# A gated cross-attention and mixture-of-experts kernel: the router's rows come back from memory by quarters and are turned by VectorE, the gate product moves to GpSimd, and first tiles and weight pieces get another order

## The chip, the cores and the metric

One core of one Trainium2 chip runs the whole kernel. The metric is the device time of one execution, in microseconds (us). TensorE is PE in the profile, VectorE is DVE, ScalarE is ACT, GpSimd is POOL; SP is the engine that issues most of the DMAs.

## The reference, cut to what matters

```python
# x: (8, 256, 512) = 2048 rows of 512; ctx the same shape; all float32
def attention(x, ctx):                    # 4 heads of 128, one Wh for Q, K and V
    Q, K, V = (einsum("bshd,hde->bshe", heads(t), Wh) for t in (x, ctx, ctx))
    scores = einsum("bshe,bthe->bhst", Q, K) / sqrt(128)
    A = maximum(abs((scores * decay_masks).sum(axis=0)), 1.0)   # summed over the batch
    O = einsum("hst,bthe->bshe", A, V)
    Y = (O - O.mean(-1)) / sqrt(O.var(-1) + 1e-3) * gamma + beta
    return relu(x @ wg) * Y @ wo

def feed_forward(x):                      # one shared expert and the best 2 of 8, H = 682
    shared = silu(x @ sw1.T) * (x @ sw3.T) @ sw2.T
    gates = top_2_normalised(softmax(x @ wr.T))
    return shared + sum_over_experts(gates * expert(x))

x = x + tanh(g_xattn) * attention(layernorm(x), ctx)
x = x + tanh(g_ffn) * feed_forward(layernorm(x))
```

## The kernel before, in words

The program is five hand-written instruction streams, one for each of TensorE, VectorE, ScalarE, GpSimd and SP, that meet only at semaphores (`wait_ge`, `then_inc`). An engine works through its stream in the order in which it is written, so an instruction that waits holds back all behind it. Every stream has two parts, from `attention` and from `route_and_feed_forward`. The 2048 rows are 16 tiles of 128 (`TILES`), each 512 wide. Large products are made in float32 by three products of halves: an operand is split into a high part (a rounded copy, mostly by ScalarE) and a low part (what the rounding lost, a subtraction by VectorE or GpSimd), and `PARTS` lists the three products.

**Attention, first loop.** It goes by chunks of four tiles. A list `plan` sets the order in which TensorE fills a ring of four PSUM banks: T (the normalised rows of a tile, transposed, `turn_xn`, L476), V (values, L487), Q (queries of a head, L494) and W (gates, `gates`, L501). ScalarE and VectorE empty them in that order: `turned_high` and `turned_low` split a transposed tile in two, `take_values` copies V. In the front, the plan starts with T0 V0 T1 T2 T3 V1, then the queries of chunk 0, then V2 V3. `keep_busy` (L531) gives TensorE matmuls of ones meanwhile.

**Attention, second loop,** `for t in range(TILES + 4)`, one row tile an iteration, in stages that lie one or more iterations apart. On TensorE: `mix(t)` (L524, the masked scores times V), the transposes of z for tile t-1 (L591; z is the product of the gate and Y), the product with `wo` for t-2 (L605), the transposes of the normalised rows of t-3 (L614, `xn_bank`), the router's logits of t-4 (L627); at t = 17 to 19 also the three spans of `up` of step 0. On VectorE: the new rows x2 of tile t-3 (L720) and their moments, the moments of `mix`'s result (L650, L651), Y (L730, L742), the low part of turned z (`ZT_lo`, L734), then the gate product, after which the transposes of z may start:

```python
dve.wait_ge(act_evac, by_act[("W", t)])
nc.vector.tensor_tensor(gate[:, t, :], gate[:, t, :], Y[:, :], ALU.mult).then_inc(z_ready, 1)
```

ScalarE normalises x2 into `xn` (two buffers), copies the transposed rows out of PSUM into `xn2T` (waiting for TensorE, L614) and the high part of turned z. GpSimd does the small arithmetic of a variance (`var_eps` L358, `rstd`, `shift`; its order is the list `turns`). SP stores `xn` to memory (`xn2_rows`) and loads the next rows of x back (`load_again`). Only tiles 0 and 1 are read back from `xn2_rows` here, by `load_quarters` on ScalarE's queue: four DMAs that bring a tile in as 32-row quarters beside each other, so that VectorE's StreamTranspose (`turn_quarters`, L124), which turns blocks of 32 by 32, gives the whole tile transposed.

In the same loop the shared expert's weights come in, cut in *pieces* of 512 columns: SP loads a piece into a ring of five places (`load_first`, after the store of tiles 2, 4, 6, 8), ScalarE makes its high part (`high_piece`, L136, at the iterations of `PIECE_AT`), VectorE its low part (`low_piece`, L147, an iteration later).

**Feed-forward,** steps s = 0 to 54, one tile of rows each: 9 tiles of the shared expert, 39 slots of sorted rows of the routed experts, then the other 7 shared tiles. TensorE does a step's `up` in three spans (`up_span`, L164, columns of both factors beside each other), turns the hidden rows (`turn_h`, L1053) and does the previous step's `down` (L1065). ScalarE does `silu` of a span (L1000), VectorE `mult(s, c)` of span c (L1149), `turn_x(s)` (rows of step s, StreamTranspose), and `x_low(s)` (L1164), on which `up` of step s waits (`x_lo`). In steps 0 to 3 VectorE also does the routing, in small operations written between these: `softmax_shift`, `probabilities`, `choose` (the two best experts), `weigh` (L1235 is in it), `sum_tiles`, `place_experts`, `find_slots`; TensorE adds two matmuls for the ranks at the end of step 1. `add_shared` (L1186) takes a step's result. The pieces of the first routed expert are split in steps 2 to 8: `TURNS` says after which step ScalarE makes which pieces' high parts; from piece 9 on GpSimd makes the low ones. Later experts' pieces are split by GpSimd alone (L880, L890).

Of the kernel before, what the change touches and what calls it, by code (L numbers as in the profile page):

```python
# [10 lines left out]
ALU = mybir.AluOpType  # L11
# [3 lines left out]
P = 128  # L15
# [5 lines left out]
E = 8  # L21
# [94 lines left out]
def load_quarters(act, io_rows, to, loaded):  # L116

    for b in range(QUARTERS):
        act.dma_start(to[b * Q:(b + 1) * Q, :].rearrange("t (a c) -> t a c", c=P),
                      io_rows[:, b * P:(b + 1) * P].rearrange("(a t) c -> t a c", t=Q)).then_inc(loaded, 16)  # L120
# [48 lines left out]
def attention(nc, io, keep, ctx):  # L169
# [33 lines left out]
    xn2T = sb("xn2T", [P, 2, KD, P], AT_XT)  # L203
# [4 lines left out]
    first_rows, first_turned = sb("first_rows", [P, D], AT_B + 55808), sb("first_turned", [P, D], AT_B + 57856)  # L208
# [4 lines left out]
    wr = sb("wr", [P, KD, E], AT_STATS + 1856)  # L213
# [8 lines left out]
    O_bank, zT_bank, wo_bank, xn_bank, logit_bank = banks[3:5], banks[0:2], (banks[2], banks[6]), banks[5], banks[7]  # L222
# [3 lines left out]
    ctx_in, first_half = [sem(f"ctx_in{q}") for q in range(2)], sem("first_half")  # L226
# [10 lines left out]
    xn2_ready, xn2_turned, xn2T_ready = sem("xn2_ready"), sem("xn2_turned"), keep["xn2T_ready"]  # L237
    xn2_out, pads_set = keep["xn2_out"], keep["pads_set"]
    first_in, first_done = sem("first_in"), sem("first_done")
# [35 lines left out]
    def sync(sp):  # L275
# [21 lines left out]

        def load_first(piece):
# [7 lines left out]
        for half, done in ((0, first_half), (1, ctx_in[0])):  # L306
            sp.dma_start(ctxT(0)[:, :, half * S:(half + 1) * S],
                         io["ctxT"].rearrange("(h p) n -> p h n", p=P)[:, :, half * S:(half + 1) * S]).then_inc(done, 16)
        sp.dma_start(wg_raw, io["wg"].rearrange("(k p) n -> p k n", p=P)).then_inc(wg_in, 16)
# [1200 lines left out]
```

## Time and profile before

| | |
|---|---|
| time, median of 3 runs | 844.2 us (842.9 to 845.3) |
| the profiled execution | 843.8 us |
| its span in the profile | 842.0 us |
| mean granted TensorE clock | 0.998 |
| TensorE busy | 831.3 us, 99% |
| VectorE busy | 660.6 us, 78% |
| GpSimd busy | 384.4 us, 46% |
| ScalarE busy | 260.1 us, 31% |
| DMA | 125.53 MB, mean 149 GB/s |

The span is the part of one execution that the hardware profiler covers; it is 1.8 us shorter than that execution's time. Engines run beside each other, so their busy times don't add up. A row of the timeline gives start, duration, engine, line, operation, what is written <- what is read, the shapes, and in brackets the idle time before and what ended it. A row of the windows gives the stretch, its length, the busy time of PE, PEld (weight loads), DVE, ACT and POOL, the granted TensorE clock (1.00 is full speed), the DMA engines' busy share and GB/s. The second loop of the attention lies between about 130 and 212 us of the span, the feed-forward behind it.

### The profile page before, as it was taken

The numbers are of one execution on the slowest core, as the hardware profiler recorded it, in microseconds if no ns is written. First come the engines' busy times: TensorE is split into PE (matmuls) and PEld (weight loads), VectorE is DVE, ScalarE is ACT, GpSimd is POOL, SyncE is SP. The second block draws the span as 40 slices with busy tenths as digits, with TensorE's granted clock in tenths as the row PEclk, the third lists the DMA queues.
The fourth block names the chain that finished last, engine by engine and source line by source line (L and its number), as shares of the span: only waits on it lengthen the run. The fifth ranks groups of instructions, "written<-read, shape, count | busy, mean of one in ns | idle before, by whom it ended". The sixth has DMA issues, their size and how long they took to land.

```text
span 842.0 us, 14656 instructions
## 1 busy us (share of the span) xinstructions
PE 831.3 (99%) x4226; PEld 730.1 (87%) x4226; DVE 660.6 (78%) x1484; ACT 260.1 (31%) x585; POOL 384.4 (46%) x472
## 2 busy tenths in 40 slices
PE   8999999999999899999999999999999999999998
PEld 7888888998888788888888888888888888888887
DVE  5453688887585788888888888888888889888885
ACT  5354423324523323222222222222222222222221
POOL 2211013232015639896771949596293690003470
PEclk9999999999999999999999999999999999999999
DMA  9992313322529835655451636455163341114483
GB/s 349 381 358 63 116 56 103 123 88 76 150 66 319 305 112 131 185 152 156 124 173 50 184 113 181 128 148 160 52 195 100 105 130 51 51 51 124 134 295 123
DMA packets 89336, 125.53 MB, mean 149 GB/s; under 512 B 10432, under 2 KB 41280, under 8 KB 89280
## 3 DMA queue, kind: packets, MB, share of 16 engines
q1 hardware_dynamic: 43840, 78.52, 30.6%
q10 hardware_dynamic: 40320, 29.44, 10.9%
q0 software_dynamic: 5120, 16.78, 5.8%
q8 instruction: 40, 0.66, 0.3%
q14 instruction: 16, 0.13, 0.1%
HBM read 87.48 MB, written 37.22 MB: 148 GB/s over the span
## 4 chain that ended last, share of the span: by engine, by line
PE 95%; DVE 3%; ACT 1%; issue 0%; POOL 0%; DVEq 0%; ACTq 0%; POOLq 0%
PE bank L164 48%; PE bank L1065 23%; PE bank L605 5%; PE bank L501 4%; PE pair L524 4%; PE bank L1068 2%; PE bank L510 1%; PE pair L501 1%; PE bank L627 1%; PE bank L487 1%; PE bank L494 1%; PE bank L614 1%; PE bank L591 1%; PE pair L1053 1%; PE pair L531 1%; DVE stats L650 1%
## 5 line engine op out<-in xcount | busy, mean ns | idle before, releaser
L164 PE MATMUL bank<-w,xT_hi 128*128 (+2 forms) x1320 | 299.4, 368 | 0.0
L1157 DVE STREAM_TRANSPOSE pair<-hid 32x192 f32<-32x192 f32 x720 | 280.0, 389 | 9.1
L164 PEld LDWEIGHTS bank<-w,xT_hi 128*128 128x128 f32 x1320 | 248.8, 188 | 23.8
L890 POOL TENSOR_TENSOR w<-places,w 128x512 fp32r<-128x512 f32 (+1 forms) x136 | 173.2, 1276 | 0.7
L1065 PE MATMUL bank<-w,hT_hi 128*128 (+1 forms) x540 | 170.3, 396 | 0.0
L164 PE MATMUL bank<-w,xT_lo 128*128 (+2 forms) x660 | 164.7, 371 | 0.1
L1000 ACT ACTIVATE hid<-bank 128x228 f32<-128x228 f32 x165 | 59.7, 362 | 313.4 <-DVE pair L1157 159.5
L164 PEld LDWEIGHTS bank<-w,xT_lo 128*128 128x128 f32 x660 | 123.4, 188 | 15.1 <-DVE xT_lo L1164 0.3
L880 POOL CAST w<-places 128x512 fp32r<-128x512 f32 (+1 forms) x128 | 76.4, 604 | 107.9 <-POOLq L926 107.6
L1065 PEld LDWEIGHTS bank<-w,hT_hi 128*128 128x128 f32 x540 | 102.1, 189 | 22.3
L1149 DVE TENSOR_TENSOR hid<-hid,bank 128x228 f32<-128x228 f32 x165 | 62.8, 382 | 68.3 <-ACT hid L1000 68.1
L1065 PE MATMUL bank<-w,hT_lo 128*128 (+1 forms) x270 | 106.7, 395 | 3.0 <-DVE hT_hi L1180 2.2
L937 POOL DMA_INDIRECT places<-routed_rows,slot x32 | 32.8, 1024 | 94.3 <-DMA routed_rows<-out_sb 74.5
L1065 PEld LDWEIGHTS bank<-w,hT_lo 128*128 128x128 f32 x270 | 51.3, 190 | 14.7 <-DVE hT_hi L1180 2.6
L984 ACT ACTIVATE out_sb<-bank 128x512 f32<-128x512 f32 x39 | 23.3, 599 | 115.5 <-PE bank L1068 115.5
L899 POOL DMA_INDIRECT slot_rows<-places,slot x32 | 31.7, 990 | 53.4 <-DVE slot L1277 36.5
L358 POOL TENSOR_SCALAR var_eps<-mv 128x1 f32<-128x1 f32 x32 | 7.7, 240 | 105.8 <-DVE mv L651 105.8
L361 POOL TENSOR_TENSOR rstd<-var_eps,neg_half 128x1 f32<-128x1 f32 x48 | 27.1, 564 | 56.6 <-DVE var_eps L657 53.1
L1177 DVE TENSOR_TENSOR hT_lo<-pair,hT_hi 128x640 fp32r<-128x640 f32 x54 | 44.5, 823 | 8.4 <-ACT hT_hi L964 8.0
L964 ACT ACTIVATE hT_hi<-pair 128x768 fp32r<-128x768 f32 x54 | 43.6, 808 | 0.0
L1164 DVE TENSOR_TENSOR xT_lo<-bank,xT_hi 128x512 fp32r<-128x512 f32 x54 | 37.3, 691 | 4.7
L124 DVE STREAM_TRANSPOSE bank<-xg 128x512 f32<-128x512 f32 x54 | 39.2, 725 | 1.7 <-DMA xg<-xn_rows 0.3
(177 smaller groups left out, 940.2 us busy)
## 6 DMA issues: line engine op xcount, KB each, us to landing
places<-in_w_up SPq DMA_DIRECT2D x100, 256.0 KB, 3.1
places<-in_w_down SPq DMA_DIRECT2D x60, 256.0 KB, 3.1
slot_rows<-zeros SPq DMA_DIRECT2D x13, 768.0 KB, 11.0
xg<-slot_rows ACTq DMA_DIRECT2D x156, 64.0 KB, 2.3
routed_rows<-out_sb ACTq DMA_DIRECT2D x39, 256.0 KB, 2.6
x_landing<-in_x SPq DMA_DIRECT2D x16, 256.0 KB, 8.5
places<-in_x SPq DMA_DIRECT2D x16, 256.0 KB, 2.9
xn_rows<-xn SPq DMA_DIRECT2D x16, 256.0 KB, 2.1
```

The costliest lines, as they stand in the source:

```text
L124: return nc.vector.transpose(to[:, :].rearrange("p (k a t) -> p a k t", k=KD, a=QUARTERS), rows[:, :].rearrange("p (a k d) -> p a k d", a= ...
L164: mm = nc.tensor.matmul(keep["banks"][c][:, 0:n], xT[a][:, k, :], moving, start=(g == 0 and k == 0), stop=(g == 2 and k == KD - 1))
L501: last = nc.tensor.matmul(bank_of(("W", i))[:, :], xnT[a][i // 4 % 2][:, k, columns(i)], wg[b][:, k, :], start=(g == 0 and k == 0), stop=( ...
L605: last = nc.tensor.matmul(wo_bank[i % 2][:, :], ZT[a][:, i % 2, k, :], wo[b][:, k, :], start=(g == 0 and k == 0), stop=(g == 2 and k == KD ...
L880: nc.gpsimd.tensor_copy(part(keep, 0, version % 2, piece), raw(keep, n)).then_inc(hi_split, 1)
L890: nc.gpsimd.tensor_tensor(part(keep, 1, version % 2, piece - 1), raw(keep, n), part(keep, 0, version % 2, piece - 1).bitcast(F32), ALU.sub ...
L964: nc.scalar.activation(hT_of(s)[0][:, :, :], hturn, ACT.Copy).then_inc(h_hi, 1)
L1000: nc.scalar.activation(hid[:, h0:h0 + n], up_bank[c][:, 0:n], ACT.Silu).then_inc(silu_done, 1)
L1065: nc.tensor.matmul(bank[:, :], (high, low)[a][:, j, :], moving(b, buf, DOWN_AT + j * D, D), start=(j == 0 and g == 0), stop=False)
L1149: nc.vector.tensor_tensor(u, u, up_bank[c][:, n:2 * n], ALU.mult).then_inc(h_done, 1)
L1157: last = nc.vector.transpose(hturn[b * Q:(b + 1) * Q, :, a * Q:(a + 1) * Q], hid[a * Q:(a + 1) * Q, HT:].rearrange("p (k n) -> p k n", n=P ...
L1177: nc.vector.tensor_tensor(hT_of(s)[1][:, :, :], hturn[:, 0:HC, :], hT_of(s)[0][:, 0:HC, :].bitcast(F32), ALU.subtract).then_inc(h_lo, 1)
```

## The change

- **Rows for the logits.** TensorE's transposes of the normalised rows (L614) and ScalarE's copies of them go. Instead SP, after the store of tile i+1, loads tile i back by quarters (`load_back`), all 16 tiles of them, and VectorE turns them (`turn_tile(t - 6)` in iteration t, the last two in the feed-forward). `xn2T`, two buffers, moves to the place of early `gate` tiles, so the first logits wait for the last gate. The logits of tile t-7 follow in iteration t, the last three in step 1. StreamTranspose leaves the columns in another order, so the host permutes `wrT` (`turned`). Tile 0's `xT` is taken from `xn2T`.
- **The gate product** goes from VectorE to GpSimd, at the end of a tile's turn in `turns`.
- **First tiles.** `plan` starts with T0 to T3; V0 to V3 come after the queries of chunk 0. ScalarE normalises tile 0 before it copies `ww_hi`. SP loads ctx's first chunk in one DMA after x's tile 3, then `wh` (before on ScalarE's queue), and `wg` after x's tiles 4 to 7.
- **Pieces.** The last pieces of the shared expert are loaded after the store of tiles 2, 4, 6, 9 (`LAST_FIRST`). Pieces 11 to 13 of the first routed expert move from step 5 to step 7.
- **Routing.** The reading of the logits, `softmax_shift`, `probabilities`, `choose` and `weigh` come later in VectorE's stream, the exponential goes into ScalarE's step 1, the matmuls of the ranks into step 2.

```diff
+LAST_FIRST = (2, 4, 6, 9)
-TURNS = {2: range(0, 3), 3: range(3, 6), 4: range(6, 9), 5: range(9, 14), 8: range(14, NP)}
+TURNS = {2: range(0, 3), 3: range(3, 6), 4: range(6, 9), 5: range(9, 11), 7: range(11, 14), 8: range(14, NP)}
...
+def turn_tile(nc, keep, dve, i):
+    dve.wait_ge(keep["quarters_in"][i % 2], 16 * QUARTERS * (i // 2 + 1))
+    if i >= 2:
+        dve.wait_ge(keep["logits_done"], i - 1)
+    turn_quarters(nc, keep["xn2T"][:, i % 2, :], keep["quarters"][:, i % 2, :]).then_inc(keep["xn2T_ready"], 1)
+
+def tile_logits(nc, keep, pe, i):
+    pe.wait_ge(keep["xn2T_ready"], i + 1)
+    for k in range(KD):
+        last = nc.tensor.matmul(keep["banks"][7][:, i * E:(i + 1) * E], keep["xn2T"][:, i % 2, k * P:(k + 1) * P],
+                                keep["wr"][:, k, :], start=(k == 0), stop=(k == KD - 1))
+    last.then_inc(keep["logits_done"], 1)
...
-    plan = [("T", 0), ("V", 0), ("T", 1), ("T", 2), ("T", 3), ("V", 1)]
+    plan = [("T", i) for i in range(4)]
     for c in range(CHUNKS):
         plan += [("Q", c, h) for h in range(HEADS)]
-        plan += [("V", 2), ("V", 3)] if c == 0 else []
+        plan += [("V", i) for i in range(4)] if c == 0 else []
...
+        def load_back(i):
+            if i == 0:
+                sp.wait_ge(at_ready, HEADS)
+            sp.wait_ge(xn2_out[i % 2], 16 * (i // 2 + 1))
+            if i >= 2:
+                sp.wait_ge(xn2T_ready, i - 1)
+            load_quarters(sp, io["xn2"][i * P:(i + 1) * P, :], quarters[:, i % 2, :], keep["quarters_in"][i % 2])
...
-            if i in (2, 4, 6, 8):
-                load_first(EARLY + RING + i // 2 - 1)
+            if i:
+                load_back(i - 1)
+            if i in LAST_FIRST:
+                load_first(EARLY + RING + LAST_FIRST.index(i))
+        load_back(TILES - 1)
...
+            else:
+                t = slot - TILES
+                pool.wait_ge(y_ready, t + 1)
+                pool.wait_ge(act_evac, by_act[("W", t)])
+                nc.gpsimd.tensor_tensor(gate[:, t, :], gate[:, t, :], Y[:, :], ALU.mult).then_inc(z_ready, 1)
...
-                for k in range(KD):
-                    last = nc.tensor.transpose(xn_bank[:, k * P:(k + 1) * P],
-                                               xn[:, i % 2, k * P:(k + 1) * P], ident[:, :])
-                last.then_inc(xn2_turned, 1)
...
+            i = t - 7
+            if 0 <= i:
+                if i == 0:
+                    pe.wait_ge(act_evac, len(by_act))
+                    pe.wait_ge(wr_in, 16)
+                tile_logits(nc, keep, pe, i)
...
-        dve.wait_ge(keep["xn2T_ready"], TILES)
         turn_x(1)
         mult(0, 0)
         link(nc.vector.memset(hid[:, HID + P - PAD:HID + P], 0.0))
         mult(0, 1)
+        turn_tile(nc, keep, dve, TILES - 2)
         mult(0, 2)
         x_low(1)
...
+        turn_tile(nc, keep, dve, TILES - 1)
...
-        weigh()
-        add_shared(1)
         mult(2, 0)
         h_low(1)
         turn_x(3)
+        weigh()
         a = sum_tiles()
         mult(2, 1)
```

TensorE's stream at the start of the program, before: T0, V0, T1 to T3, V1, then the first query (L476 is `turn_xn`, L487 `values`, L494 `query`).

```order
L531 MATMUL pair<-ones 128x128 x7
L476 MATMUL pair<-ident,x_landing 128x128 x4
L487 MATMUL bank<-wh,places 128x128 x4
L476 MATMUL bank<-ident,x_landing 128x128 x8
L476 MATMUL pair<-ident,x_landing 128x128 x4
L487 MATMUL bank<-wh,places 128x128 x4
L494 MATMUL bank<-xnT_hi_62,ww_lo 128x512
```

The same place of the changed kernel (its `turn_xn` is L497, `query` L512), where T0 to T3 stand alone ahead of the first query.

```order
L549 MATMUL pair<-ones 128x128 x7
L497 MATMUL pair<-ident,x_landing 128x128 x4
L497 MATMUL bank<-ident,x_landing 128x128 x12
L512 MATMUL pair<-xnT_hi_62,ww_lo 128x512
L512 MATMUL pair<-xnT_lo_64,ww_hi 128x512
```

TensorE's stream of the changed kernel from the fourth query to the first scores (`values` is L505, `scores` L528).

```order
L512 MATMUL bank<-xnT_hi_62,ww_lo 128x512
L512 MATMUL bank<-xnT_lo_64,ww_hi 128x512
L512 MATMUL bank<-xnT_hi_62,ww_hi 128x512
L505 MATMUL pair<-wh,places 128x128 x4
L505 MATMUL bank<-wh,places 128x128 x12
L528 MATMUL bank<-QT,places 128x256
L528 MATMUL bank<-QT,places 128x128
```

The values of tiles 0 and 1 moved from between the transposes to behind the queries, where all four tiles' values stand together.

VectorE's stream in an iteration of the second loop of the attention that splits a piece, before.

```order
L720 SCALAR_TENSOR_TENSOR x_all<-bank,tanh_gates,places 128x512
L650 BN_STATS stats<-x_all 128x6
L651 BN_AGGR mv<-stats 128x2
L650 BN_STATS stats<-pair 128x6
L651 BN_AGGR mv<-stats 128x2
L730 SCALAR_TENSOR_TENSOR Y<-pair,mv,gamma 128x512
L734 TENSOR_TENSOR ZT_lo<-bank,ZT_hi 128x512
L742 SCALAR_TENSOR_TENSOR Y<-Y,rstd,beta 128x512
L745 TENSOR_TENSOR gate<-gate,Y 128x512
L147 TENSOR_TENSOR w<-places,w 128x336
```

The same iteration of the changed kernel; its line numbers are a few higher (L125 is `turn_quarters`, L164 `low_piece`).

```order
L720 SCALAR_TENSOR_TENSOR x_all<-bank,tanh_gates,places 128x512
L652 BN_STATS stats<-x_all 128x6
L653 BN_AGGR mv<-stats 128x2
L652 BN_STATS stats<-pair 128x6
L653 BN_AGGR mv<-stats 128x2
L730 SCALAR_TENSOR_TENSOR Y<-pair,mv,gamma 128x512
L734 TENSOR_TENSOR ZT_lo<-bank,ZT_hi 128x512
L742 SCALAR_TENSOR_TENSOR Y<-Y,rstd,beta 128x512
L125 STREAM_TRANSPOSE xn2T<-quarters 128x4x4x32
L164 TENSOR_TENSOR w<-places,w 128x336
```

The gate product at the end went, and a StreamTranspose of the loaded quarters stands in its place, ahead of the piece's subtraction.

VectorE's stream at the start of the feed-forward, before: `turn_x(1)`, the three `mult` of step 0, `x_low(1)`, then the logits' copy (L1303).

```order
L124 STREAM_TRANSPOSE bank<-xg 128x4x4x32
L1149 TENSOR_TENSOR hid<-hid,bank 128x228
L1298 MEMSET hid 128x2
L1149 TENSOR_TENSOR hid<-hid,bank 128x227 x2
L1164 TENSOR_TENSOR xT_lo<-bank,xT_hi 128x512
L1303 COPY logits<-bank 128x128
L1212 TENSOR_REDUCE small<-logits 128x16
L1213 TENSOR_TENSOR lt<-logits,small 128x128
```

The same place of the changed kernel (L1153 is `mult`, L1168 `x_low`).

```order
L125 STREAM_TRANSPOSE bank<-xg 128x4x4x32
L1153 TENSOR_TENSOR hid<-hid,bank 128x228
L1300 MEMSET hid 128x2
L1153 TENSOR_TENSOR hid<-hid,bank 128x227
L125 STREAM_TRANSPOSE xn2T<-quarters 128x4x4x32
L1153 TENSOR_TENSOR hid<-hid,bank 128x227
L1168 TENSOR_TENSOR xT_lo<-bank,xT_hi 128x512
L125 STREAM_TRANSPOSE xn2T<-quarters 128x4x4x32
L1153 TENSOR_TENSOR hid<-hid,bank 128x228
```

The StreamTranspose of tile 14 came in ahead of `mult(0, 2)`, that of tile 15 behind `x_low(1)`, and the logits' copy moved out of this stretch.

## Rows read from the trace of the kernel before

**Rows 1.** Page, part 1: busy us, share of the span, instructions.

```profile
PE 831.3 (99%) x4226; PEld 730.1 (87%) x4226; DVE 660.6 (78%) x1484; ACT 260.1 (31%) x585; POOL 384.4 (46%) x472
```

**Rows 2.** Chain of waits, one loop iteration: start us, us, engine, tile, line.

```profile
148.96 1.89 PE pair L524 x16
...
151.28 2.81 PE bank L605 x12
...
154.09 0.44 PE bank L614 x4
154.53 0.79 PE bank L627 x8
```

**Rows 3.** Timeline of VectorE, the same iteration.

```profile
148.13 0.74 DVE L720 SCALAR_TENSOR_TENSOR x_all<-bank,tanh_gates,places 128x512 f32<-128x512 f32 x1
...
150.88 0.70 DVE L650 BATCH_NORM_STATS2 stats<-pair 128x6 f32<-128x512 f32 x1 [1.06 <-PE pair L524]
...
153.87 0.69 DVE L745 TENSOR_TENSOR gate<-gate,Y 128x512 f32<-128x512 f32 x1
154.48 0.70 DVE L124 STREAM_TRANSPOSE first_turned<-first_rows 128x512 f32<-128x512 f32 x1
```

**Rows 4.** GpSimd's instructions by line and form: busy us, mean ns | idle.

```profile
L890 POOL TENSOR_TENSOR w<-places,w 128x512 fp32r<-128x512 f32 x128 | 166.2, 1299 | 0.7
```

**Rows 5.** Timeline of VectorE and GpSimd at 205 us.

```profile
204.76 0.66 DVE L147 TENSOR_TENSOR w<-places,w 128x512 fp32r<-128x512 f32 x1
...
204.93 0.57 POOL L358 TENSOR_SCALAR var_eps<-mv 128x1 f32<-128x1 f32 x1 [2.34 <-DVE mv L651]
```

**Rows 6.** Chain of waits in the front, TensorE.

```profile
9.19 0.92 PE bank L487 x8
...
17.18 1.80 PE bank L487 x16
...
29.23 3.03 PE pair L501 x12
```

**Rows 7.** Chain of waits at the passage to the feed-forward.

```profile
193.46 1.90 PE pair L524 x16
...
235.12 0.66 PE pair L1053 x6
...
240.76 3.47 PE bank L1065 x15
244.46 2.48 PE bank L164 x12
```

**Rows 8.** Page, part 5: VectorE's `mult`, busy us, mean ns | idle.

```profile
L1149 DVE TENSOR_TENSOR hid<-hid,bank 128x228 f32<-128x228 f32 x165 | 62.8, 382 | 68.3 <-ACT hid L1000 68.1
```

**Rows 9.** Timeline of VectorE, step 2.

```profile
232.22 0.17 DVE L1235 TENSOR_TENSOR small<-small 128x16 f32<-128x16 f32 x1
...
233.40 0.75 DVE L1186 SCALAR_TENSOR_TENSOR x_all<-bank,tanh_gates,x_all 128x512 f32<-128x512 f32 x1
...
243.32 0.68 DVE L1164 TENSOR_TENSOR xT_lo<-bank,xT_hi 128x512 fp32r<-128x512 f32 x1
```

**Rows 10.** ScalarE's timeline at 285 us, the chain, and windows of three stretches.

```profile
284.77 1.29 ACT L136 ACTIVATE w<-places 128x512 fp32r<-128x512 f32 x2 [5.62 <-DMA places<-in_w_down]
...
289.59 5.30 PE bank L1065 x15
...
12.00:14.00 2.00, 1.52 (x12) 1.35 (x12) 1.37 (x3) 0.96 (x2) 0.00 (x0) 1.00 1.05 406
287.40:289.60 2.20, 0.01 (x1) 0.01 (x1) 1.54 (x4) 2.20 (x8) 0.60 (x1) 1.00 0.96 350
291.00:292.00 1.00, 1.00 (x3) 0.77 (x3) 0.96 (x4) 0.00 (x0) 0.69 (x2) 0.50 0.92 314
```

**Rows 11.** Page, part 6: DMA issues, KB each, median us to landing.

```profile
xg<-slot_rows ACTq DMA_DIRECT2D x156, 64.0 KB, 2.3
...
x_landing<-in_x SPq DMA_DIRECT2D x16, 256.0 KB, 8.5
```

More of the change, by code:

```diff
@@ L206, in attention @@
     zeros = sb("zeros", [P, D], AT_XG)
-    first_rows, first_turned = sb("first_rows", [P, D], AT_B + 55808), sb("first_turned", [P, D], AT_B + 57856)
+    quarters, xn2T = sb("quarters", [P, 2, D], AT_B + 55808), sb("xn2T", [P, 2, D], AT_B)
+    keep["quarters"], keep["xn2T"] = quarters, xn2T
     stats = sb("stats", [P, 3 * TILES, 6], AT_STATS)
@@ L304, in sync @@
             load_x(i)
[L306 to L309, printed above, removed]
+        sp.wait_ge(x_land[3], 16)
+        load_ctx(0)
+        sp.dma_start(wh[:, :, :], io["wh"]).then_inc(wh_in, 16)
         for i in range(4, XL):
             load_x(i)
+        sp.dma_start(wg_raw, io["wg"].rearrange("(k p) n -> p k n", p=P)).then_inc(wg_in, 16)
         load_ctx(1)
@@ L396, in weights_high @@
                 nc.scalar.activation(high[:, k, :], whole[:, k, :], ACT.Copy).then_inc(w_hi, 1)
+        normalise(0)
         act.wait_ge(ww_done, HEADS)
@@ L400, in scalar @@
                              ACT.Copy).then_inc(ww_hi, 1)
-        normalise(0)
         normalise(1)
@@ L540, in tensor @@
         pe.wait_ge(ident_in, 16)
-        turn_xn(0)
-        pe.wait_ge(wh_in, 16)
-        values(0)
-        for i in range(1, 4):
-            bank_free(("T", i))
+        for i in range(4):
             turn_xn(i)
-        bank_free(("V", 1))
-        values(1)
         pe.wait_ge(ww_ready, 1)
@@ L554, in tensor @@
             if c == 0:
-                for i in range(2, 4):
+                pe.wait_ge(wh_in, 16)
+                for i in range(4):
                     bank_free(("V", i))
@@ L684, in vector @@
                                 wwT[0][:, :, :].bitcast(F32), ALU.subtract).then_inc(ww_ready, 1)
-        turned_low(0)
-        take_values(0)
-        for i in range(1, 4):
+        for i in range(4):
             turned_low(i)
-        for i in range(1, 4):
+        for i in range(4):
             take_values(i)
@@ L1077, in tensor @@
             up(s, 0, buf)
+            if s == 1:
+                tile_logits(nc, keep, pe, TILES - 3)
             turn_h(s - 1)
+            if s == 1:
+                tile_logits(nc, keep, pe, TILES - 2)
             up(s, 1, buf)
-            up(s, 2, buf)
             if s == 1:
+                tile_logits(nc, keep, pe, TILES - 1)
                 pe.wait_ge(split_other, NP)
-            down(s - 1, 0, down_taken if s > 1 else None, s - 1)
-            if s == 1:
+            if s == 2:
                 pe.wait_ge(cst_in, 32)
@@ L1309, in vector @@
         turn_x(2)
+        mult(1, 1)
+        dve.wait_ge(keep["logits_done"], TILES)
+        link(nc.vector.tensor_copy(keep["logits"][:, :], rank_bank[:, 0:TILES * E]))
+        softmax_shift()
+        mult(1, 2)
+        x_low(2)
         probabilities()
         choose(0)
-        mult(1, 1)
+        add_shared(1)
         choose(1)
-        mult(1, 2)
-        x_low(2)
-        weigh()
-        add_shared(1)
         mult(2, 0)
@@ L1414, in build @@
         }
+        keep["quarters_in"] = [sem(f"quarters_in{q}") for q in range(2)]
         for name in ("hi_other", "split_other", "split", "cst_in", "x_in", "x_hi", "x_lo", "up_done", "gates_ready",
```

75 lines of the change are left out of this document (23 added, 52 removed).

## The prediction

> **What bounds the kernel now.** I read the page's busy shares first, then the chain that ended last, then the timelines of the four places that the diff touches. TensorE is busy 831.3 us of the span of 842.0 [rows 1], and the chain is TensorE nearly throughout. So an edit counts only if it takes work from TensorE, adds work where TensorE is what others wait for, or opens or closes one of its waits.
>
> In the attention's second loop TensorE works without a break: the four entries and the transposes of z between the first two repeat every 154.53 + 0.79 - 148.96 = 6.36 us [rows 2]. VectorE goes through an iteration in 6.35 us (148.13 to 154.48), of which 1.06 is waiting for TensorE: 5.29 of its own [rows 3]. So TensorE sets this loop. In the front it does not: between its entries at 17.18 (V of tiles 2 and 3) and 29.23 the chain runs over VectorE, GpSimd and ScalarE, starting from the copy of V's last tile [rows 6].
>
> **The change part by part.**
>
> Transposes. TensorE loses 16 times 0.44 us (154.09, [rows 2]): -7.0 us. The logits' matmuls (0.79) stay; three of them only move into step 1. The loop's period becomes 5.92.
>
> What must keep up with 5.92: VectorE loses a gate product and gains a StreamTranspose. They stand 0.61 apart and the latter takes 0.70 [rows 3], so its 5.29 becomes about 5.3 to 5.4. Every third iteration splits a piece, 0.66 more. The product on GpSimd is bounded below by VectorE's own 0.69 [rows 3] and above by GpSimd's subtraction of the same size, 1.30 [rows 4]; I take 1.3, same engine and shape. From the end of `mix` to the product's end is then (153.87 - 150.88) + 0.1 + 1.3 = 4.4 us; TensorE needs the product after z's transposes, `wo`, logits and the next `mix`, 5.92 later. The slack is 1.5 us, enough for a late piece. Only for tile 15 is there no next `mix` to cover it: 4.4 against 0.44 + 2.81 + 0.79 = 4.04, **+0.4**. DMAs: 16 times four quarter loads on SP's queue, where a store and a reload of a tile's rows stand in each iteration. Loads of tile j are issued once tile j-2 is turned, and needed two iterations later: 11.8 us, against 2.3 to land after their issue [rows 11]. SP waits for that turn with the next store behind it, but the next rows to store come half an iteration later. Hidden; what it costs if the cover is gone is the last rival.
>
> One thing bears on that slack. At 204.93 a GpSimd instruction of one column starts while VectorE's piece subtraction, two SBUF inputs, runs (204.76, 0.66 long), and ends 0.08 us after it [rows 5]: they exclude each other. The product will so hold back a piece subtraction behind the StreamTranspose by about 0.7. VectorE's iteration with a piece is then 5.3 + 0.7 + 0.66 = 6.7, the mean of three 5.8, still under 5.92; nothing is added. The Trainium skill's SBUF — State Buffer (two separate sides) says that GpSimd and a VectorE operation in a 2-port mode or with two SBUF inputs hold one port pair exclusively, for the whole instruction. By that rule the one-input transpose is free, the piece is held as above and the sum stays 837.1 below; without it (rival 2) it would be 841.0. The trace agrees as far as rows 5 go.
>
> Front. V of tiles 0 and 1 was done between the first transposes (9.19, 0.92 us), where TensorE waits for ScalarE and VectorE anyway; now all four come behind the queries, and VectorE's chain starts from the last of them. Two tiles cost 1.80 at 17.18 [rows 6]: **+1.8**. Below, it is nothing only if that chain had slack, and it is on the chain that ended last. The queries themselves don't start earlier: ScalarE's normalise and evacuate sequence behind the first transpose is unchanged. The loads in another order I cost at nothing: wg comes later by 1 MB but is split only after V's copies, themselves 1.8 later; if it came over 2 us late, each further us would count.
>
> The passage to the feed-forward, 193.46 to 244.46, 51.0 us [rows 7]. TensorE's work there: 24.35 in the attention's last five iterations (by rows 2 and an up span of 2.48), twice 3 x 2.48 + 0.66 + 3.70 = 11.8 for steps 1 and 2, 0.5 for the ranks: 48.5. The rest, 2.5, is waiting: most of it for the normalised rows of tiles 13 to 15 at the transposes that go. **-2.5**. Two new waits stand against it.
> First, VectorE turns tile 14 ahead of `mult(0, 2)` and `x_low(1)`, and may do so only when the logits of tile 12 are done, TensorE's last work before step 1. TensorE then waits 0.70 (the transpose, [rows 3]) + 0.39 ([rows 8]) + 0.68 (`x_low`, [rows 9]) and about 0.3 of handovers: **+2.1**. Queued behind that turn is all of step 0's end; tile 15's turn comes after `x_low(1)` and has three us to spare.
> Second, in step 2 VectorE now does `weigh` between `turn_x(3)` and `x_low(3)`: five instructions, 1.18 us (232.22 to 233.40, [rows 9]). Before, `x_low(3)` ended at 244.0 [rows 9] and TensorE's next span stands at 244.46 [rows 7], its weights loaded before that: hardly any slack. The ranks moved into that step give TensorE 0.5 more to do, and 1.18 - 0.5 leaves **+0.7**; with all of the half us as slack it would be 0.2. In return the choosing's eleven small operations no longer stand before `x_low(2)`; TensorE hardly waited there, as `down` covered it, so I count that at nothing beyond the 2.5.
>
> Pieces of the first routed expert. ScalarE sat 5.62 us at 284.77 for pieces 11 to 13 and so did `silu` late; TensorE stood from 287.4 to 289.6, and then took 5.30 us over the 15 matmuls [rows 10] that take 3.47 elsewhere [rows 7], its clock at 0.50 meanwhile. `TURNS` takes these pieces two steps, over 22 us, later. What is late next: their second halves on GpSimd, needed only at step 10, with a step and a half to spare. **-2.2 - 1.8 = -4.0**.
>
> The clock. In rows 10 TensorE's granted clock went to 0.50, the 1.2 GHz level, after it stood still for 2.2 us, while it stayed at 1.00 from 12 to 14 us with 0.48 us idle in two. The change makes two gaps between these: about 1.7 us before the first query (V's first tile no longer fills it; the transposes there shrink to four short groups), and the 2.1 before step 1. Each costs 0 by the latter row and 1.8 by the former. Both lie nearer the former, but no row shows a drop under 2.2; I take one of the two: **+1.8**.
>
> Sum: -7.0 + 0.4 + 1.8 - 2.5 + 2.1 + 0.7 - 4.0 + 1.8 = -6.7 on a profiled execution of 843.8 us (span 842.0 and 1.8 around it): **837.1 us**, 0.8% under the median of 844.2.
>
> **The rivals.**
> 1. Neither gap or both drop the clock: 835.3 or 838.9. I count both within the forecast's own range, 834.6 to 839.6 with half a us on each term.
> 2. GpSimd's product holds the loop. If the SBUF-to-SBUF transpose too can't run beside it, VectorE's iteration is 5.3 + 0.7 = 6.0, with a piece 6.7, mean 6.2 against 5.92: 13 iterations by 0.3, 3.9 more, 841.0. For it: rows 5. Against: the transpose has one input. 12 in 100.
> 3. The wait at 287 doesn't go, or comes back at the pieces' new places in steps 7 to 10: 4.0 back, 841.1. For it: the 5.62 us are a landing behind the tiles' row loads, which stay on SP's queue ahead of the pieces. Against: the pieces are asked for 22 us later. 9 in 100.
> 4. Better: V's two tiles cost little in front, as the rows arrive sooner and loads don't share bandwidth with ctx. Without 1.8 and with no drop: 833.5. 7 in 100.
> 5. Slower: the quarter loads land late. At the loop's end the load for tile 14 reuses tile 12's place, so two landings L stand in a row ahead of `x_low(1)`. I work out that at L = 2.3 tile 14's rows are there 1.2 us before the logits release the turn (the store of tile 15, whose issue stands ahead on SP, decides); from L = 3.8 each us costs two. At 8.5 us, the landing of x in the front [rows 11], it costs 9.4: 846.5. Over L = 8.6 it is slower than 844.2 by 0.3%. For it: pieces of 512 bytes a row, on the queue of the reloads. Against: the same quarters land in 2.3 on ScalarE's queue, and DMA engines have room at this place. 5 in 100.
>
> **How the numbers follow.** The forecast has 67 in 100, the rivals 2 to 5 the other 33. A range from 833.2 to 841.2 takes in rivals 2 to 4 and leaves out the last and part of the others' spread. Within 0.3% of 844.2 is 841.7 to 846.7, about what can be told from no change here: faster by more 0.88 (the forecast, rival 4, most of 2 and 3), the same 0.07, slower 0.05.
>
> **What would show it.** Right: no transposes of xn on TensorE; the loop's period 5.9 with no TensorE wait before z's transposes; gates(1) about 1.8 later than 29.2; a wait of about 2 us before step 1 that ends with `x_low(1)`, one under 1 us before step 3; none at the former 287; the clock at 0.50 for some 3.7 us in one or both places. Wrong: a period of 6.2 or more with VectorE never idle (rival 2); ScalarE waiting for a piece's DMA in steps 7 to 9 (rival 3); VectorE's transposes released by the quarters' DMA (rival 5); no shift in the front (rival 4).

## The result and the profile after

The changed kernel takes 838.14 us, median of 4 runs (836.27 to 839.53), against 844.32 before: a ratio of 0.9931, with a 95% interval of 0.9913 to 0.9949. Run again unaltered on another chip, it gave 0.9941 (0.9921 to 0.9961). The forecast was 837.1 in a range of 833.2 to 841.2, so the time lies within it, and it is faster by 0.6 to 0.7%. The profiled execution is the quickest of the four: 836.27 us, span 834.5.

| | before | after |
|---|---|---|
| profiled execution, its span | 843.8, 842.0 | 836.3, 834.5 |
| second `gates` of the front (its start) | 29.23 | 30.10 |
| start of the last `mix` (tile 15) | 193.46 | 186.63 |
| first span of step 3 | 244.46 | 240.75 |
| from there to the end of the span | 597.5 | 593.8 |

The four stretches between these points change by +0.9, -7.7, +3.1 and -3.8 us, together -7.5, as the spans do.

Page, part 1, of the changed kernel ([rows 1] before): TensorE has 8.5 us less to do, VectorE as much as before, GpSimd 20 us more.

```profile
PE 822.8 (99%) x4162; PEld 723.6 (87%) x4162; DVE 661.6 (79%) x1483; ACT 251.8 (30%) x569; POOL 404.3 (48%) x488
```

Chain of waits in an iteration of its second loop ([rows 2]). L542 is `mix`, L604 the transposes of z, L618 `wo`, L140 the logits.

```profile
168.87 1.89 PE pair L542 x16
170.76 0.44 PE bank L604 x4
171.20 2.81 PE bank L618 x12
174.00 0.79 PE bank L140 x8
174.79 1.89 PE pair L542 x16
```

The transposes of 0.44 are gone and TensorE got nothing in their place: 5.92 us from one `mix` to the next, against 6.36. That is -0.44 in each of 12 iterations of the stretch, and three tiles' logits of 0.79 that moved behind it: -7.65 of its -7.7.

Its timeline of VectorE and GpSimd in an iteration with a piece ([rows 3, 5]): L125 is the turn of the quarters, L400 the gate product, L164 the piece's subtraction.

```profile
173.67 0.71 DVE L125 STREAM_TRANSPOSE xn2T<-quarters 128x512 f32<-128x512 f32 x1
173.83 1.26 POOL L400 TENSOR_TENSOR gate<-gate,Y 128x512 f32<-128x512 f32 x1 [1.19 <-DVE Y L742]
174.30 1.35 DVE L164 TENSOR_TENSOR w<-places,w 128x512 fp32r<-128x512 f32 x1
```

The turn runs beside the product and takes its usual 0.71; the product takes 1.26. The subtraction, which took 0.66 before, takes 1.35 and ends 0.56 after the product. The holding back goes both ways: fourteen of the sixteen products take 1.26 to 1.29, and the two that start while a VectorE subtraction of two SBUF inputs runs (at 123.96 and 150.72, the subtractions of 0.69 at 123.79 and 150.56) take 1.65 and 1.66.

Chain of waits in the front ([rows 6]): L512 queries, L505 values, L519 gates.

```profile
13.24 0.94 PE pair L512 x3
...
16.27 0.89 PE pair L505 x8
17.16 2.69 PE bank L505 x24
...
30.10 3.06 PE pair L519 x12
```

Timeline of the passage to the feed-forward, in brackets the idle time before and its releaser: the transposes of z of tile 15, the turn of tile 14, `x_low(1)` and the first products of steps 1 and 3.

```profile
192.92 0.66 PE L604 MATMUL bank<-ident,gate 128*128 128x128 f32 x4 [0.36 <-POOL gate L400]
...
210.20 0.71 DVE L125 STREAM_TRANSPOSE xn2T<-quarters 128x512 f32<-128x512 f32 x1 [1.18 <-PE bank L140]
...
211.11 0.68 DVE L1168 TENSOR_TENSOR xT_lo<-bank,xT_hi 128x512 fp32r<-128x512 f32 x1
211.84 1.09 PE L181 MATMUL bank<-w,xT_lo 128*128 128x456 f32 x4 [1.75 <-DVE xT_lo L1168]
...
240.75 1.09 PE L181 MATMUL bank<-w,xT_lo 128*128 128x456 f32 x4 [0.37 <-DVE xT_lo L1168]
```

The turn of tile 14 waits for TensorE's last logits and stands ahead of `x_low(1)`, on which TensorE then waits for 1.75 us. Windows of the same kernel behind that wait (length, busy of PE, PEld, DVE, ACT, POOL, granted clock, DMA share, GB/s):

```profile
211.84:213.00 1.16, 1.16 (x6) 1.07 (x7) 0.00 (x0) 0.00 (x0) 0.00 (x0) 1.00 0.88 305
...
214.00:215.00 1.00, 1.00 (x4) 0.87 (x3) 0.00 (x0) 0.00 (x0) 0.00 (x0) 0.50 1.08 313
```

The clock went from 1.00 to 0.50, that is from 2.4 to 1.2 GHz, and the chain shows what that cost: the first span took 3.90, against 2.76 behind the same wait at a clock of 1.00 (second trace, next section), the logits behind it 1.21 for 0.79, together 1.6. The last three rows are steps 5 and 6, where the stall of [rows 10] was.

```profile
211.84 3.90 PE bank L181 x12
215.74 1.21 PE bank L140 x8
...
272.78 3.47 PE bank L1064 x15
276.48 7.46 PE bank L181 x36
283.94 3.47 PE bank L1064 x15
```

VectorE waits for the quarters' DMA twice, at the loop's end, and nothing behind it is late; by the list of DMA issues the 64 loads land 2.1 us after their issue.

```profile
202.60 0.71 DVE L125 STREAM_TRANSPOSE xn2T<-quarters 128x512 f32<-128x512 f32 x1 [0.81 <-DMA quarters<-xn_rows]
...
204.98 0.71 DVE L125 STREAM_TRANSPOSE xn2T<-quarters 128x512 f32<-128x512 f32 x1 [1.09 <-DMA quarters<-xn_rows]
```

### The profile page after: what moved, and what is told of

It reads as the page before. It is cut to its first block, busy times and chain, and to the rows that moved or that the text cites. A ratio compares the mean times of both kernels' runs of the same rounds, so it can differ in the third digit from the quotient of the medians.

```text
span 834.5 us, 14585 instructions
## 1 busy us (share of the span) xinstructions
PE 822.8 (99%) x4162; PEld 723.6 (87%) x4162; DVE 661.6 (79%) x1483; ACT 251.8 (30%) x569; POOL 404.3 (48%) x488
## 4 chain that ended last, share of the span: by engine, by line
PE 95%; DVE 2%; ACT 1%; DMA 0%; issue 0%; POOL 0%; ACTq 0%; DVEq 0%
PE bank L181 49%; PE bank L1064 23%; PE bank L618 5%; PE bank L519 4%; PE pair L542 4%; PE bank L1067 2%; PE bank L140 1%; PE bank L528 1%; PE pair L519 1%; PE bank L505 1%; PE bank L512 1%; PE bank L604 1%; PE pair L1052 1%; PE bank L497 0%; DMA whT<-in_whT 0%; PE pair L528 0%
## 5 line engine op out<-in xcount | busy, mean ns | idle before, releaser
L1153 DVE TENSOR_TENSOR hid<-hid,bank 128x228 f32<-128x228 f32 x165 | 63.0, 383 | 61.2 <-ACT hid L1001 60.9
L1168 DVE TENSOR_TENSOR xT_lo<-bank,xT_hi 128x512 fp32r<-128x512 f32 x54 | 37.3, 691 | 4.8
L125 DVE STREAM_TRANSPOSE bank<-xg 128x512 f32<-128x512 f32 x54 | 39.2, 725 | 1.4
```

The lines of the kernel that those rows point to most:

```text
L1153: nc.vector.tensor_tensor(u, u, up_bank[c][:, n:2 * n], ALU.mult).then_inc(h_done, 1)
```

## The experiments

All start from the changed kernel, and ratios are to the kernel before on the same chip. The first four ran on one chip, the next four on a second, the last four on a third. The changed kernel itself ran on the first of these alone. On the third, the kernel before had a mean clock under 1.000 in 8 of 10 executions (median 844.99 us), on the other two in 12 of 40 (843.28 and 842.99), so a ratio from the third looks some 0.2% better than one from the others.

**The changed kernel again.**

> The changed kernel unaltered, for a second trace and as the base of the others. If the trace after is typical: span 834.5 give or take 1.5 us, ratio to the kernel before 0.991 to 0.995, a wait of 1.75 us before step 1 with the clock at 0.50 behind it, 0.4 before step 3. If its 836.27 us was a lucky run: another wait or a second clock drop (in front, before the first query) shows, worth 1.8.

837.66 us (836.94 to 838.43), ratio 0.9941 (0.9921 to 0.9961). Timeline of TensorE: the second gates, and the start of step 1; then a window in the queries.

```profile
32.41 0.96 PE L519 MATMUL pair<-wg_hi,xnT_lo 128*128 128x512 f32 x3 [0.34 <-DVE xnT_lo L663]
...
214.10 1.10 PE L181 MATMUL bank<-w,xT_lo 128*128 128x456 f32 x4 [1.75 <-DVE xT_lo L1168]
215.04 1.82 PE L181 MATMUL bank<-w,xT_hi 128*128 128x456 f32 x8
```

```profile
14.00:15.00 1.00, 1.00 (x4) 0.76 (x3) 0.00 (x0) 0.28 (x1) 0.00 (x0) 0.50 1.04 389
```

The waits are the same, 1.5 us before the first query and 1.75 before step 1, but here the clock fell at the first (gates 2.3 later) and not at the second (first span 2.76, from 214.10 to the end of the last row). The mean clock of the changed kernel's eight executions is 0.995 to 0.998; that of the kernel before is 1.000 in 30 of the 50 that stand beside these experiments. So the fall that its profiled execution had at step 6 is one that most of these don't have.

**Pieces 11 to 13 back at step 5.**

```diff
-TURNS = {2: range(0, 3), 3: range(3, 6), 4: range(6, 9), 5: range(9, 11), 7: range(11, 14), 8: range(14, NP)}
+TURNS = {2: range(0, 3), 3: range(3, 6), 4: range(6, 9), 5: range(9, 14), 8: range(14, NP)}
```

> Pieces 11 to 13 of the first routed expert back at step 5. Theory: the stall of 2.2 us before step 6's down comes back with the clock at 0.50 behind it: 3.8 us longer than the changed kernel. Rival: the stall went because the loads ahead of these pieces come earlier now: no change, under 0.5 us.

840.05 us (838.41 to 840.96), ratio 0.9959 (0.9935 to 0.9983): 2.4 us over the changed kernel beside it. ScalarE's and TensorE's timeline:

```profile
280.50 0.63 ACT L153 ACTIVATE w<-places 128x512 fp32r<-128x512 f32 x1 [4.56 <-DMA places<-in_w_down]
...
285.84 0.50 PE L1064 MATMUL bank<-w,hT_lo 128*128 128x512 f32 x1 [1.70 <-DVE hT_hi L1184]
```

ScalarE waits for the piece's DMA again and TensorE for what follows on `silu`, 1.7 us. The clock did not fall here this time (it fell before step 1). The theory holds for the stall; its clock part is not in every execution, and is smaller than it seemed. By the chain, the 15 matmuls of this `down` take 3.74 at a clock of 1.00, where they take 3.47 without a wait ahead of them and took 5.30 in the profiled execution of the kernel before:

```profile
285.84 3.74 PE bank L1064 x15
```

**The pause before step 1 filled with dummy products.**

```diff
+        for _ in range(7):
+            nc.tensor.matmul(rank_bank[:, 2 * P:3 * P], ident[:, :], ident[:, :], start=True, stop=True)
         for s in range(1, FIRST + 1):
             pe.wait_ge(x_lo, s + 1)
```

> Seven dummy 128x128 products on TensorE between the last attention work and step 1 (about 1.5 us of the 1.75 us wait). Theory: the slow 3.90 us span behind the wait is the clock's answer to the pause; with TensorE busy the wait for x_low(1) stays, the clock stays at 1.00 and the span takes 2.5: 1.8 us shorter. Rival: the clock falls there whatever TensorE did, or the products only delay step 1: no change or up to 0.5 longer.

837.24 us (834.47 to 841.49), ratio 0.9932 (0.9915 to 0.9948): no change on the median. In its trace the span behind the filled pause takes 2.76 at clock 1.00, so the fall there went, as the theory has it, but in front the clock fell. One of ten executions had clock 1.000, and it is the quickest, 834.47. TensorE's timeline in front:

```profile
5.73 1.77 PE L555 MATMUL bank<-whT 128*128 128x128 f32 x8 [0.47 <-DMA whT<-in_whT]
...
14.23 0.76 PE L512 MATMUL pair<-xnT_hi,ww_lo 128*128 128x512 f32 x1 [1.50 <-DVE xnT_lo L663]
```

This also answers for the front: the product of Wh with itself takes 1.77 here, as in the profiled execution of the kernel before, and 1.16 in the changed kernel's; the first query stands at 14.23, as before (14.16), and not at 13.24.

**Tile 14 turned behind `x_low(1)`.**

```diff
-        turn_tile(nc, keep, dve, TILES - 2)
         mult(0, 2)
         x_low(1)
+        turn_tile(nc, keep, dve, TILES - 2)
         turn_tile(nc, keep, dve, TILES - 1)
```

> The turn of tile 14 moved behind x_low(1). Theory: VectorE's turn of 0.71 us, released by the logits of tile 12, is what delays x_low(1); without it x_low(1) is bound by ScalarE's high part, which ended at 210.2: the wait of 1.75 us becomes 0.85, and the clock, after a pause of that length, stays at 1.00: 2.7 us shorter (0.9 if the clock still falls). Rival: the wait is ScalarE's (silu and the high part behind the last up span) and stays at 1.7: no change.

836.48 us (834.9 to 837.12), ratio 0.9918 (0.9898 to 0.9938). TensorE's first product of step 1:

```profile
213.90 1.10 PE L181 MATMUL bank<-w,xT_lo 128*128 128x456 f32 x4 [0.87 <-DVE xT_lo L1168]
```

The pause went from 1.75 to 0.87, as expected, and the clock stayed there; in front it fell instead. Three of the four executions have a mean clock of 0.995 or 0.996, so most still pay for a fall, and the median gains 1.2, not 2.7.

**The gate product back on VectorE.**

```diff
-                nc.gpsimd.tensor_tensor(gate[:, t, :], gate[:, t, :], Y[:, :], ALU.mult).then_inc(z_ready, 1)
...
+                dve.wait_ge(y_ready, t + 1)
+                dve.wait_ge(act_evac, by_act[("W", t)])
+                nc.vector.tensor_tensor(gate[:, t, :], gate[:, t, :], Y[:, :], ALU.mult).then_inc(z_ready, 1)
```

> The gate product back on VectorE, all else as changed. Theory: VectorE's iteration is 5.3 + 0.7 = 6.0 us, 6.7 with a piece, mean 6.2 against TensorE's 5.92, so the loop's period rises to 6.0 to 6.3, 2 to 4 us over the loop; a piece's subtraction falls from 1.35 to 0.66 us, and tile 15's wait of 0.4 goes. Rival: VectorE's part hides in the slack that the two-iteration distance gives: period 5.92, no change.

843.75 us (840.58 to 849.82), ratio 1.0009 (0.9983 to 1.0035): the whole gain is gone. Its timeline, and its list of TensorE's waits (total, times, longest):

```profile
163.02 0.66 PE L599 MATMUL bank<-ident,gate 128*128 128x128 f32 x4 [0.49 <-DVE gate L741]
163.51 0.47 DVE L164 TENSOR_TENSOR w<-places,w 128x336 fp32r<-128x336 f32 x1
```

```profile
PE bank L599 <- DVE gate L741: 3.5, 6, 1.7
```

Six iterations from 154.57 to 191.80 last 6.2 us on average, the mean that rival 2 had worked out for a VectorE that is held 0.7 longer. So VectorE was close to being the bound: without the move to GpSimd, 0.16 of the 0.44 us an iteration would have been left. From the second `gates` to the last `mix` this trace takes 159.57 us, 3.0 more than the changed kernel's, within the 2 to 4 expected. The piece's subtraction (336 columns) takes 0.47 here and 1.17 beside the product. One expectation failed: tile 15's wait did not go, it grew from 0.36 to 1.65, as the chain runs over VectorE throughout by then and no next `mix` covers its last product:

```profile
199.52 0.66 PE L599 MATMUL bank<-ident,gate 128*128 128x128 f32 x4 [1.65 <-DVE gate L741]
```

The median's loss is more than this, 0.7 to 0.8% over the changed kernel by the ratios; in this trace the clock fell in front as well as before step 1, and the ten executions' mean clocks are 0.990 to 0.997.

**Dummy transposes in TensorE's loop.**

```diff
+            if 3 <= t < TILES + 3:
+                for k in range(KD):
+                    nc.tensor.transpose(banks[5][:, k * P:(k + 1) * P], ident[:, :], ident[:, :])
```

> Four dummy transposes into a free bank on TensorE in each of the 16 iterations, in the place of those that the change removed. Theory: TensorE sets the loop, each group costs its 0.44 us: period 6.36, 6.5 to 7.0 us longer. Rival: the loop is now set by VectorE and GpSimd, and the groups fall into TensorE's waits: under 3 us.

845.47 us (842.51 to 847.78), ratio 1.0031 (1.0014 to 1.0047): 0.9 to 1.0% over the changed kernel by the ratios, 7.6 to 8.4 us, more than expected, at mean clocks of 0.992 to 0.998. The traces, where both have one fall, before step 1, differ by 6.6 (spans of 841.1 and 834.5), as expected. Its chain (L627 are the dummies):

```profile
166.46 1.89 PE pair L542 x16
...
171.59 0.44 PE bank L627 x4
...
172.82 1.89 PE pair L542 x16
```

6.36 us again. TensorE sets the loop, and each group costs its full 0.44 there.

**Tile 0 normalised behind the copy of `ww_hi`, as before the change.**

```diff
-        normalise(0)
         act.wait_ge(ww_done, HEADS)
         nc.scalar.activation(wwT[0][:, :, :], S_bank[0][:, :].rearrange("p (h d) -> p h d", h=HEADS),
                              ACT.Copy).then_inc(ww_hi, 1)
+        normalise(0)
```

> ScalarE normalises tile 0 behind the copy of ww_hi again, as before the change. Theory A: the first query came 0.92 us earlier (14.16 to 13.24) by this order alone: first query at 14.1, second gates at 31.0, 0.9 us longer. Theory B: it came earlier since the values no longer stand between the transposes and the first small product ran at the full clock (1.16 against 1.77 us): first query at 13.3 to 13.6, under 0.4 longer.

838.29 us (836.13 to 842.2), ratio 0.9955 (0.9936 to 0.9974). Chain in front:

```profile
13.00 0.94 PE pair L512 x3
...
29.87 3.02 PE pair L519 x12
```

Theory A falls by the trace: the first query is not later, so ScalarE's order did not make it early (counted from the start of the product of Wh, it comes after 8.00 us here and 7.90 in the changed kernel). The time can't tell: the ratio is 0.1 to 0.2% above the changed kernel's two, and the intervals overlap.

**The front's fill order and loads as before.**

```diff
-    plan = [("T", i) for i in range(4)]
+    plan = [("T", 0), ("V", 0), ("T", 1), ("T", 2), ("T", 3), ("V", 1)]
...
-        plan += [("V", i) for i in range(4)] if c == 0 else []
+        plan += [("V", 2), ("V", 3)] if c == 0 else []
...
```

The rest of the edit puts the loads of ctx, `wh` and `wg`, and the streams of TensorE and VectorE in front, back to match.

> The front's fill order (values of tiles 0 and 1 between the transposes) and the order of its loads as before the change, tile 0 still normalised first. If the values behind the queries cost 1.8 us and the order on ScalarE gave 0.9 back: first query at 13.2 to 13.5, second gates at 28.3 to 28.6, 1.6 us shorter than the changed kernel. If the earlier query came from taking the values out and from the loads' new order: first query at 14.1, second gates at 29.2, 0.9 shorter.

835.45 us (834.26 to 836.39), ratio 0.9915 (0.9896 to 0.9933): 0.2 to 0.3% better than the changed kernel. Chain in front (L516 queries, L523 gates):

```profile
14.78 1.64 PE bank L516 x6
...
29.85 3.02 PE pair L523 x12
```

Neither time was met. The first query comes 1.54 later than in the changed kernel's trace. 0.79 of that is the product of Wh, which starts later (6.13 for 5.34), as the load of whT landed later; the other 0.75 is this order's. From the first query to the second gates it is 15.07, as before the change, against 16.86 with it: the values behind the queries cost 1.79 there and give 0.75 back ahead of it. In this order TensorE's longest pause in front, once it has started, is 1.2 (for whT; 1.0 between the transposes), and the clock stayed; that can be part of what the median gains.

**Pause before step 1 closed with work.** The turn of tile 14 as above, and:

```diff
             up(s, 0, buf)
-            if s == 1:
-                tile_logits(nc, keep, pe, TILES - 3)
             turn_h(s - 1)
...
+                tile_logits(nc, keep, pe, TILES - 3)
```

> Tile 14 turned behind x_low(1), and the logits of tile 13, whose rows are turned by then, done in the pause before step 1. Theory: the pause of 1.75 us shrinks to under 0.2, as 0.8 us of it was VectorE's turn and 0.8 is filled by work taken out of step 1; the clock stays at 1.00 there. 1.6 us shorter than the changed kernel, 3.3 in an execution whose clock would have fallen there; if the clock falls in front instead, as it did in the traces of three kernels without a fall at step 1, the second gates stand at 32.4 and only the 1.6 remain. Rival: moving the turn makes the logits of tile 14 late: a wait of 0.5 or more in step 1.

835.79 us (833.32 to 836.63), ratio 0.9882 (0.986 to 0.9905). TensorE's first product of step 1, with no idle time ahead of it:

```profile
213.39 1.09 PE L181 MATMUL bank<-w,xT_lo 128*128 128x456 f32 x4
```

No wait is left before step 1 and the clock stays there; in front it fell in the trace. From the second gates to step 3 the trace is 1.7 us shorter than the changed kernel's second one, which also lost its clock in front alone (207.29 against 209.02), where 1.6 was expected. The rival's wait did not come.

**Front filled with dummy products.**

```diff
         for i in range(4):
             turn_xn(i)
+        keep_busy(6)
         pe.wait_ge(ww_ready, 1)
```

> Six dummy 128x128 products on TensorE (1.3 us) ahead of the first query, where it pauses for 1.5 us. Theory: the clock's fall in front (second gates at 32.4 and not 30.1) comes from that pause, in about half of the executions; with it filled, the second gates stand at 30.1, the clock falls before step 1 (span of 3.7 us, not 2.6), and the median falls by about 1 us with less spread. Rival: the pauses between the transposes ahead of it do it, and the second gates still come at 32.4 in some executions: no change.

838.48 us (834.86 to 840.62), ratio 0.9919 (0.9894 to 0.9945). The second gates stand at 30.25 with the clock at 1.00, and step 1 shows no fall either, against the expectation. But a stall at step 6 is back. Chain of waits there:

```profile
274.86 6.68 DMA xg<-xn_rows
...
284.33 5.30 PE bank L1065 x15
```

This time it is not a piece: the rows of step 7 land 6.7 us after their issue, VectorE waits to turn them with `mult` and the low half of the hidden rows behind, TensorE stands for 1.8 us and its clock falls (5.30 for 3.47). The change took one cause of a stall from this stretch; another comes and goes there: VectorE waits for these rows 2.4 us here, 1.5 with the gate product back on VectorE, 0.7 with the pause closed, and not at all in the changed kernel's first trace. The run can't tell what the front alone is worth.

**Both pauses closed, `weigh` in step 6.** The edits of the last two, and `weigh()` out of step 2, behind `add_shared(6)`.

> Both pauses taken away (the dummy products in front, the turn of tile 14 behind x_low(1), the logits of tile 13 ahead of step 1), and weigh in step 6, where VectorE waits for it with nothing urgent. Against the changed kernel's best trace (834.5): 1.6 for the pause, 1.5 for the clock, 0.4 for weigh: span 831.0, time 832.8, clock 1.00 throughout. Rival: the clock finds another pause (between the transposes in front): 835 to 836.

834.0 us (833.51 to 836.66), ratio 0.9877 (0.9859 to 0.9896). TensorE's timeline at step 1:

```profile
209.02 1.84 PE L140 MATMUL bank<-wr,xn2T 128*128 128x8 f32 x16
210.84 1.09 PE L181 MATMUL bank<-w,xT_lo 128*128 128x456 f32 x4
```

Step 1 follows the logits without a wait; the mean clock is 1.000 in four of five executions and 0.999 in the profiled one. Span 831.7, 0.7 over what was expected: steps 6 and 7 take 1.3 more than in the changed kernel. TensorE waits there twice for the halves of the hidden rows, 0.23 and 0.52, and each `down` behind a wait takes 0.27 more. Ahead of the second of these stands `weigh` (see the next run), which is no freer here than in step 2.

**The same with the front as before the change.**

> The same, but with the front's order and loads as before the change instead of dummy products; there TensorE's longest pause ahead of the first query was 1.0 us and the clock stayed. Second gates at 29.2 to 29.9: span 830.5 to 831, time 832.5. Rival as above: 835.

834.58 us (833.87 to 835.4), ratio 0.9876 (0.9857 to 0.9894), clock 1.000 in three of four. The span of 832.8 is 2 over what was expected. Timeline of GpSimd and VectorE in step 6: L921 is the subtraction of two pieces, L1250 the first operation of `weigh`; then TensorE's `down`.

```profile
288.49 2.17 POOL L921 TENSOR_TENSOR w<-places,w 128x512 fp32r<-128x512 f32 x2
289.05 1.66 DVE L1250 TENSOR_TENSOR small<-small 128x16 f32<-128x16 f32 x1
...
293.15 0.50 PE L1077 MATMUL bank<-w,hT_lo 128*128 128x512 f32 x1 [1.98 <-DVE hT_hi L1195]
```

An addition of 16 columns that takes 0.16 in the changed kernel lasts 1.66 beside GpSimd's subtraction, and `down` waits 2.0 us for what VectorE does behind it. My place for `weigh` was wrong. Both combined kernels beat the kernel before by 1.2% on this chip. Against the changed kernel their medians are 3.1 to 4.1 us lower, 0.4 to 0.5%, on different chips; the ratios' 0.5 to 0.7% are flattered by the third chip, as said above.

## Why the prediction was right

With its terms sorted into the four stretches of the table, the moved logits included, the forecast was +1.8, -7.65, +3.1 and -4.0 us; the profiled executions gave +0.9, -7.7, +3.1 and -3.8.

**The loop: right, to the hundredth.** Period 5.92; the dummy transposes bring back 6.36. The tile 15 term of +0.4 is 0.36 in the trace.

**VectorE's cover: right, with the mechanism.** That GpSimd's product would hold back a piece's subtraction by about 0.7, and not the turn, is what the timeline shows (1.35 against 0.66, the turn 0.71 throughout). By the rule of the Trainium skill's SBUF — State Buffer (two separate sides), a VectorE instruction with two SBUF inputs and a GpSimd instruction that reads SBUF shut each other out of the shared ports, whichever starts first, until it ends: the trace agrees, as the subtraction of 0.66 ends 0.56 after the product, and the turn, with one input, did not grow. Rival 2, in which the turn is held too, falls; its 6.2 is what came when the product was put back.

**Front, +1.8: the cost right, what came with it missed.** From the first query to the second gates it is 16.86 against 15.07, +1.79. The trace shows only +0.9, as the first query came 0.92 earlier, where the prediction said that the queries don't start earlier. Most of that is luck: the product of Wh with itself took 1.16 and not 1.77, which differs between executions of the same front. The kernel before, then the changed one:

```profile
5.31 1.77 PE L537 MATMUL bank<-whT 128*128 128x128 f32 x8
5.34 1.16 PE L555 MATMUL bank<-whT 128*128 128x128 f32 x8 [0.20 <-DMA whT<-in_whT]
```

The rest came with the new front. From the start of that product to the first query it takes 8.85 before and 8.50 in the changed front where the product also takes 1.77; where it takes 1.16, it is 7.90 in the changed kernel, and 8.65 and 9.24 in the two traces with the old order put back (in the second a value waits 0.90 for ctx). So the new order gave 0.35 to 1.3 back, and the front's net cost is 0.4 to 1.4, not 1.8. The rows of x landed sooner too (median 6.2 us for 8.5), as rival 4 had it; whether that helped the queries is not shown.

**The passage, -2.5 + 2.1 + 0.7: its terms mis-sized, its sum right.** The step that failed is the one that took TensorE's waiting before as 51.0 less the work added up from rows, 2.5. A window over that stretch has TensorE busy for 49.97 of 51.0: it waited 1.0. The new waits were smaller as well, 1.75 and 0.37 for 2.1 and 0.7. The window of the kernel before, and one of the two waits in it for normalised rows (the other is 0.38 at 203.49):

```profile
193.46:244.46 51.00, 49.97 (x274) 43.46 (x274) 32.90 (x86) 21.71 (x41) 5.64 (x14) 1.00 0.29 89
212.13 0.66 PE L614 MATMUL bank<-ident,xn 128*128 128x128 f32 x4 [0.48 <-ACT xn L454]
```

The rest of the 2.5 was work, some of which went as well: both groups of transposes behind these waits took 0.66, not 0.44, and the first span of step 2 took 2.76 behind a short wait before and 2.48 after. With the logits moved in and the clock's 1.8 the forecast makes +3.1 of this stretch, and +3.1 it was, because the errors cancel: the forecast took away 0.8 too much waiting and work before, and added 0.5 too much for the three new waits (1.75, 0.37 and 0.36, and 0.22 for the group of transposes alone behind the last) and 0.2 too much for the clock.

**Pieces, -4.0: right as read from the profiled executions (-3.8), too much for the median.** 2.2 is the stall, and putting the pieces back cost 2.4. The 1.8 was not all clock: 0.27 comes with any wait ahead of this `down` (3.74 for 3.47 at full clock), 1.56 with the fall, and that is paid only in an execution in which the clock falls; 30 of the 50 of the kernel before show 1.000.

**The clock, +1.8 for one of two pauses: right in kind, a guess in size.** Of the six traces with both pauses it fell before step 1 alone in four, as in the changed kernel's own, in front alone in one, and at both in one. That one of the two would fall was a choice between two rows and not worked out; and a fall before step 1 cost 1.6, one in front 1.4 to 2.8. All eight executions of the changed kernel have a mean clock under 1.000. Its profiled one has the highest clock of its four (0.998, the others 0.995 to 0.997) and is the quickest by 1.6 us, so the median gained less than the profiled pair: 6.2 against 7.5.

Rivals 3 and 5 did not come in the changed kernel: no wait for a piece's DMA in steps 7 to 9, and the quarters land in 2.1, under the 3.8 from which rival 5 would cost. Rival 5's sign did show, two turns released by the quarters' DMA, but TensorE was not late for it.

## What to carry to other kernels

When a step is taken from the engine that sets a loop, first add up the next engine's iteration with everything it is given in return: here VectorE with one product more would have eaten most of the loop's gain. A pause of some two microseconds on TensorE costs itself and, in many executions, as much again in clock; look for work that is ready (here the logits of a tile already turned) to put into it. And one profiled execution can hold a fall that most don't: compare its mean clock with that of the other runs before a term rests on it.

## What the runs showed of the hardware that was not expected

The clock's fall is a matter of the execution, not of the kernel alone. Over the fourteen traces TensorE paused for 1.5 to 2.2 us at 21 places (before the first query, before step 1, at step 6), and behind 13 of these the granted clock went to 0.50 (behind the one other pause of this length, 1.65 in the loop with the gate product back on VectorE, it did not); the same pause of the same program fell in one execution and not in another (before step 1: yes in the changed kernel's trace, no when it ran again). Behind pauses of 1.2 or less at these places, or filled ones, it fell in none. Each fall cost 1.4 to 2.8 us: 1.5 to 1.6 before step 1 and at step 6, 1.4 to 2.8 in front. Why it came at one pause rather than the other stays open.
